# A four-layer graph kernel on one core: the passage from its second to its third layer reordered

## The chip, the cores and the metric

One core of one Trainium2 chip. The time is that of one execution on the device, in microseconds (us); less is better. Five engines work side by side, each through its own instructions in order: TensorE (PE, with its weight loads as PEld), VectorE (DVE), ScalarE (ACT), GpSimd (POOL), and SyncE (SP), which here only issues DMAs.

## The reference

Four graph layers over one adjacency matrix, each followed by a residual sum and a layer norm. Matters here are the second layer (attention over rows of `adj`, 16 tiles of 128 rows) and the third (attention from four dot products of each row, and two products with `adj`).

```python
x = _layernorm(x + _L0_gnn_ref(x, adj, L0_gnn_W, L0_gnn_b))
x = _layernorm(x + _L1_gnn_ref(x, adj, ...))
x = _layernorm(x + _L2_gnn_ref(x, adj, adj, ...))
x = _layernorm(x + _L3_gnn_ref(x, adj, L3_gnn_W, L3_gnn_b))

# L1: edge_att = softmax(where(adj > 0, h @ h.T, NEG_BIG), axis=1)
#     out = adj * (node_att * edge_att) @ (x @ weight) + bias
# L2: s_left, s_right, and the two gates' x part: four dot products of each row of x
scores = s_left[:, None] + s_right[None, :]
e = jnp.where(adj_a != 0, jnp.exp(-leaky_relu(scores, 0.01)), 0.0)
attn = e / (jnp.sum(e, axis=1, keepdims=True) + 1e-05)
x_a = attn @ h
x_b = adj_b @ (x @ W_gcnb) + b_gcnb
return sigmoid(attn_a * x_a + attn_b * x_b)
```

`x` is 2048 x 256, `adj` 2048 x 2048, all float32.

## The kernel before

Every fp32 product is made of three matmuls in a reduced fp32 format: each operand is split into a high part, a copy that ScalarE makes (`activation` with Copy), and a low part, which VectorE (or GpSimd) makes by subtracting the high part from the operand. The order of the work on each engine is written out by hand; the engines meet at semaphores alone, and an engine that waits holds everything behind it.

**Second layer.** `tile(t)`, for t up to 15 (`NT` = 16), handles 128 rows. TensorE makes scores (`score`) in PSUM, VectorE masks them (`mask`), ScalarE takes the exponent, VectorE multiplies by `adj` (`weight_rows`), TensorE turns the rows in four groups (`turn(t, g)`), ScalarE and VectorE copy out high and low parts of each group (`high(t, g)`, `low(t, g)`), and TensorE sums (`weigh(t, g)`; the last one raises `summed`). One tile later VectorE adds the result to the rows of X and takes their statistics (`take_rows`), GpSimd raises variance to -0.5 (`inverse_root`), VectorE normalises (`normalise_tile`). Then come the four dot products of the row that the third layer needs: GpSimd multiplies the rows by the four vectors of GW into `row_dots` (`multiply`, four instructions), ScalarE sums them (`sum_dots`). `row_dots` is one buffer, so `multiply(t)` waits until `sum_dots(t-1)` is done:

```python
def multiply(t):
    if t >= 1:
        pool.wait_ge(dots_taken, t * 4)
    pool.wait_ge(normed1, t + 1)
...
for t in range(NT - 2):
    inverse_root(t, t % 2)
    multiply(t)
```

**Third layer.** Four chunks of 512 columns, each in eight halves h of two row tiles; u counts the halves through the chunks. For the product with `adj` a half needs `high_half` (ScalarE) and `low_half` (VectorE calls it as `adj_low(u)`), then TensorE runs `adj(c, h)`. For the attention it needs `leak` (ScalarE, from `sleft` and the dot products), `exponent_half` (ScalarE), `masked_half` (VectorE, into EM), `add_z` (VectorE), `att_high_half` (ScalarE), `att_low_half` (VectorE), then `att(c, h)`. Both products need the features of all rows split (`split_high` on ScalarE into UH, `split_low` on VectorE into UL, four quarters). UH and UL are read by the second layer's last `weigh` too, so `split_high(0)` waits on `summed`. `sleft` comes from `left_diagonals(c)` (VectorE), `left_rows(c)` (TensorE), `copy_left(c)` (ScalarE). TensorE's order in chunk 0 is `adj` 0 to 3, then `att(0, h-4)` and `adj(0, h)` in turn for h from 4 to 7, then `left_rows(3)`, then `att` 4 to 7.

The raw halves of `adj` stand in a ring of eight tile slots. SyncE loads halves 0 to 3 as the second layer's last tiles leave it; then it waits on `rows_read1` for all 16 tiles (the first instruction of `take_rows(15)`), issues nine small loads for the weights, and only then loads half 4 and on, each once `half_low` and `att_masked` have counted the half whose slot it takes. SyncE's program isn't changed.

## Time and profile before

| | |
|---|---|
| median of 3 runs | 725.1 us (722.75 to 726.36) |
| the profiled execution | 726.43 us, its span 724.6 us |
| TensorE busy | 663.5 us, 92% of the span |
| VectorE busy | 604.1 us, 83% |
| ScalarE busy | 373.4 us, 52% |
| GpSimd busy | 194.2 us, 27% |

The span is what the trace covers; the time has some 1.8 us around it. Shares are averages over stages that have different limits, so the passage has to be read by itself. In the trace it lies from about 350 us (the last tile of the second layer) to about 420 us (the middle of the first chunk of the third).

### The profile page before, as it was taken

The page shows a single profiled execution, that of the slowest core. Times are in us where ns is not written, and L with a number is a line of the kernel's source. Part 1 is how long each engine was busy: PE and PEld are TensorE (multiplying, and loading weights), DVE is VectorE, ACT ScalarE, POOL GpSimd, SP SyncE. Part 2 cuts the span into 40 slices and gives each one's busy share as a digit, 9 for nine tenths or more (in the row PEclk, how much of TensorE's full clock was granted, in tenths as well). Part 3 has the DMA queues.
Part 4 walks back from the last instruction along what each step waited for, and adds up shares of the span by engine and source line. Part 5 has one row for each costly group of instructions (what it writes and reads, how often), then busy time and mean ns, then how long its engine had stood idle before and what let it go on. Part 6 is the DMA issues. An engine that isn't in the chain of part 4 may idle for free.

```text
span 724.6 us, 10577 instructions
## 1 busy us (share of the span) xinstructions
PE 663.5 (92%) x3952; PEld 584.0 (81%) x3952; DVE 604.1 (83%) x1072; ACT 373.4 (52%) x603; POOL 194.2 (27%) x176
## 2 busy tenths in 40 slices
PE   5589899999799999999886979999999999799994
PEld 4479899999799999999864758887887878588883
DVE  3788867989778989999979969899799798876673
ACT  2234334534535656656687589658668425234320
POOL 3753681106003333434285000000000024400000
PEclk9699999999899999999998999999999999899998
DMA  8992004000113131232222222212212163355501
GB/s 296 381 337 81 1 1 161 1 1 1 59 59 117 59 118 66 110 117 102 73 96 88 98 77 87 88 59 89 85 59 88 59 195 117 117 174 175 175 25 34
DMA packets 36482, 74.74 MB, mean 103 GB/s; under 512 B 3024, under 2 KB 9808, under 8 KB 34384
## 3 DMA queue, kind: packets, MB, share of 16 engines
q1 hardware_dynamic: 36432, 74.07, 29.5%
q8 instruction: 32, 0.52, 0.3%
q14 instruction: 18, 0.15, 0.1%
HBM read 71.96 MB, written 2.10 MB: 102 GB/s over the span
## 4 chain that ended last, share of the span: by engine, by line
PE 46%; DVE 26%; issue 5%; ACT 2%; POOL 2%; POOLq 0%; DVEq 0%; ACTq 0%
PE PS L157 13%; PE PS L737 8%; PE PS L1441 8%; PE PS L171 6%; PE PS L708 5%; PE PS L725 3%; DVE EL L1491 2%; DVE EM L1483 2%; DVE Zacc L1555 2%; DVE ring L901 2%; DVE ring L921 2%; PE PS L425 2%; DVE WL L912 2%; DVE stats L185 1%; DVE X L204 1%
## 5 line engine op out<-in xcount | busy, mean ns | idle before, releaser
L198 POOL TENSOR_TENSOR rstd<-rstd,mhalf 128x4 f32<-128x4 f32 x12 | 15.4, 1280 | 335.1 <-DVE rstd L193 335.1
L425 PE MATMUL PS<-UH,MH 128*128 128x256 f32 x256 | 76.1, 297 | 6.0 <-DVE ML L482 6.0
L1152 DVE TENSOR_TENSOR ML<-ring,MH 128x1024 fp32r<-128x1024 f32 x54 | 65.8, 1221 | 18.1 <-ACT MH L1236 17.5
L737 PE MATMUL PS<-UH,WH 128*128 128x256 f32 x256 | 76.2, 298 | 0.8 <-DVE WL L912 0.8
L803 ACT ACTIVATE WH<-PS 128x512 fp32r<-128x512 f32 x64 | 37.8, 593 | 74.9 <-PE PS L725 74.9
L425 PE MATMUL PS<-UH,ML 128*128 128x256 f32 x256 | 74.7, 292 | 0.0
L425 PE MATMUL PS<-UL,MH 128*128 128x256 f32 x256 | 74.6, 292 | 0.0
L737 PE MATMUL PS<-UH,WL 128*128 128x256 f32 x256 | 73.2, 286 | 0.0
L737 PE MATMUL PS<-UL,WH 128*128 128x256 f32 x256 | 73.2, 286 | 0.0
L869 POOL TENSOR_TENSOR row_dots<-X,GW 128x256 f32<-128x256 f32 x64 | 50.6, 821 | 47.5 <-DVE X L946 45.3
L1236 ACT ACTIVATE MH<-ring 128x1024 fp32r<-128x1024 f32 x32 | 33.9, 1060 | 54.5 <-PE PS L1441 45.3
L157 PE MATMUL PS<-MH,UH 128*128 128x512 f32 x128 | 52.3, 408 | 7.4 <-DVE ML L1152 4.8
L157 PE MATMUL PS<-EH,UH 128*128 128x512 f32 x128 | 54.5, 426 | 4.5 <-DVE EL L1491 4.5
L425 PEld LDWEIGHTS PS<-UH,MH 128*128 128x128 f32 x256 | 51.5, 201 | 7.1 <-issue 6.9
L352 ACT ACTIVATE MH<-A,dis 128x512 fp32r<-128x512 f32 x48 | 34.7, 723 | 43.4 <-PE PS L425 43.4
L1441 PE MATMUL PS<-MH,UH 128*128 128x512 f32 x128 | 52.0, 406 | 4.1 <-DVE UL L1182 4.1
L912 DVE TENSOR_TENSOR WL<-PS,WH 128x512 fp32r<-128x512 f32 x64 | 43.8, 687 | 10.8 <-ACT WH L803 10.7
L157 PE MATMUL PS<-EL,UH 128*128 128x512 f32 x128 | 52.4, 409 | 0.0
L157 PE MATMUL PS<-EH,UL 128*128 128x512 f32 x128 | 52.3, 409 | 0.0
L425 PEld LDWEIGHTS PS<-UL,MH 128*128 128x128 f32 x256 | 51.6, 202 | 0.3
L1441 PE MATMUL PS<-ML,UH 128*128 128x512 f32 x128 | 51.8, 405 | 0.0
L425 PEld LDWEIGHTS PS<-UH,ML 128*128 128x128 f32 x256 | 51.4, 201 | 0.0
(190 smaller groups left out, 2016.9 us busy)
## 6 DMA issues: line engine op xcount, KB each, us to landing
ring<-adjT SPq DMA_DIRECT2D x20, 1024.0 KB, 5.1
ring<-adj SPq DMA_DIRECT2D x16, 1024.0 KB, 4.7
ring<-adjT SPq DMA_DIRECT2D x32, 512.0 KB, 3.6
A<-adjT SPq DMA_DIRECT2D x12, 1024.0 KB, 14.3
X<-x SPq DMA_DIRECT2D x4, 512.0 KB, 11.6
out<-X SPq DMA_DIRECT2D x4, 512.0 KB, 5.4
bias<-b SPq DMA_DIRECT2D x3, 128.0 KB, 4.8
A<-W_saT SPq DMA_DIRECT2D x1, 256.0 KB, 3.3
```

The costliest lines, as they stand in the source:

```text
L157: last = pe.matmul(PS[:, bank + k, :], u[:, jt, fc], m, start=(jt == 0 and n == 0), stop=(jt == NT - 1 and n == 2))
L171: last = pe.matmul(out, t[:, k, j * P:j * P + P], w[:, k, :], start=(k == 0 and n == 0), stop=(k == DK - 1 and n == 2))
L352: act.activation(MH[:, n % SLOTS0, :], A[c][:, t, :], ACT.Copy, scale=dis[:, t:t + 1]).then_inc(high0, 1)
L425: last = pe.matmul(PS[:, 2 * c + i // 2, (i % 2) * D:(i % 2) * D + D], m[:, n % SLOTS0, cols], u[:, t, :], start=False, stop=(t == NT - 1 ...
L708: last = pe.matmul(PS[:, c, off:], a[:, k, rows], b[:, k, cols], start=(k == 0 and n == 0), stop=(k == DK - 1 and n == 2))
L737: last = pe.matmul(PS[:, 6 + t % 2, 0:D], w[:, jt, :], u[:, jt, :], start=(jt == 0 and n == 0), stop=(jt == NT - 1 and n == 2))
L803: act.activation(WH[:, UJ * g:UJ * g + UJ, :].rearrange("p t i -> p (t i)"), PS[:, 4 + g % 2, :], ACT.Copy).then_inc(turned_high, 1)
L869: pool.tensor_tensor(row_dots[:, g, :], X[:, t, :], GW[:, g, :], ALU.mult).then_inc(multiplied, 1)
L912: v.tensor_tensor(WL[:, w, :].rearrange("p t i -> p (t i)"), PS[:, 4 + g % 2, :], WH[:, w, :].rearrange("p t i -> p (t i)").bitcast(F32), ...
L1152: eng.tensor_tensor(ML2[:, h % HS, :, :], raw, MH2[:, h % HS, :, :].bitcast(F32), ALU.subtract).then_inc(half_low, 1)
L1236: act.activation(MH2[:, h % HS, :, :], ring[:, HJ * h:HJ * h + HJ, :], ACT.Copy)\
L1441: last = pe.matmul(PS[:, c * 2 + k, :], u[:, jt, fc], m[:, h % HS, r, :], start=(jt == 0 and n == 0), stop=(jt == NT - 1 and n == 2))
```

## The change

What it does, engine by engine. GpSimd loses its four `low_half` (halves 0 to 3), which VectorE now does; `inverse_root(15)` moves ahead of `multiply(14)`. ScalarE does the last tile's `high` copies ahead of the first ring copies, with `copy_left(0)`, `leak(0, 0)` and `exponent_half(0, 0)` between them; `split_high(0)` and `(1)` follow each other; `sum_dots(12)` to `sum_dots(15)` all move back; `high(0, 3)` to `high(0, 5)` move up. VectorE does `left_diagonals(0)` inside the last tile, `masked_half(0, 0)` before `normalise_tile(14)`, and `left_diagonals(3)` later. TensorE's and SyncE's orders stay.

```diff
@@ ScalarE, end of the second layer
             exponent(NT - 1, 1)
             high(NT - 2, 3)
-            sum_dots(act, NT - 4)
+            high(NT - 1, 0)
+            high(NT - 1, 1)
+            copy_left(act, 0)
+            leak(act, 0, 0)
+            high(NT - 1, 2)
+            exponent_half(act, 0, 0)
+            high(NT - 1, 3)
             high_half(act, 0, 0)
             high_half(act, 0, 1)
-            copy_left(act, 0)
-            for g in range(NU):
-                high(NT - 1, g)
@@ GpSimd
             inverse_root(NT - 2, 0)
-            low_half(pool, 0, 0, raw_half(0))
+            inverse_root(NT - 1, 1)
             multiply(NT - 2)
-            low_half(pool, 0, 1, raw_half(1))
-            inverse_root(NT - 1, 1)
-            low_half(pool, 0, 2, raw_half(2))
-            low_half(pool, 0, 3, raw_half(3))
             multiply(NT - 1)
@@ VectorE, tile(t)
                 if t < NT - 1:
                     mask_bias(t + 1, 1 - s, (t + 1) // 2)
+                else:
+                    left_diagonals(v, 0)
@@ VectorE, end of the second layer
-            left_diagonals(v, 0)
             tile(NT - 1)
+            low(NT - 1, 1, 0)
+            low(NT - 1, 1, 1)
             take_rows(NT - 2, 0)
-            for g in range(NU):
-                low(NT - 1, 1, g)
+            low(NT - 1, 1, 2)
+            left_diagonals(v, 1)
+            low(NT - 1, 1, 3)
+            masked_half(v, 0, 0)
+            low_half(v, 0, 0, raw_half(0))
+            left_diagonals(v, 2)
             normalise_tile(NT - 2, 0)
-            left_diagonals(v, 1)
-            left_diagonals(v, 2)
-            masked_half(v, 0, 0)
             split_low(v, 0, high2, features2)
+            low_half(v, 0, 1, raw_half(1))
             take_rows(NT - 1, 1)
             split_low(v, 1, high2, features2)
+            low_half(v, 0, 2, raw_half(2))
+            low_half(v, 0, 3, raw_half(3))
             normalise_tile(NT - 1, 1)
@@ ScalarE, third layer
-            leak(act, 0, 0)
-            sum_dots(act, NT - 3)
-            exponent_half(act, 0, 0)
-
-            act.wait_ge(summed, NT)
             split_high(act, 0, normed1, high2)
-            leak(act, 0, 1)
             split_high(act, 1, normed1, high2)
             high(0, 2)
+            leak(act, 0, 1)
+            high(0, 3)
             exponent_half(act, 0, 1)
             att_high_half(act, 0, 0)
-            high(0, 3)
+            sum_dots(act, NT - 4)
             split_high(act, 2, normed1, high2)
-            sum_dots(act, NT - 2)
             copy_left(act, 1)
             leak(act, 0, 2)
+            high(0, 4)
+            exponent_half(act, 0, 2)
             att_high_half(act, 0, 1)
-            exponent_half(act, 0, 2)
             split_high(act, 3, normed1, high2)
-            sum_dots(act, NT - 1)
+            sum_dots(act, NT - 3)
             copy_left(act, 2)
-            high(0, 4)
             leak(act, 0, 3)
+            high(0, 5)
+            exponent_half(act, 0, 3)
             att_high_half(act, 0, 2)
-            exponent_half(act, 0, 3)
+            sum_dots(act, NT - 2)
@@ ScalarE, slot(u): leak(u+2), att_high_half(u), high(u+3), exponent_half(u+2)
-                if u + 3 < NC * NH:
+                if u == 2:
+                    sum_dots(act, NT - 1)
+                elif u + 3 < NC * NH:
                     high((u + 3) // NH, (u + 3) % NH)
@@ VectorE, third layer
             masked_half(v, 0, 1)
+            split_low(v, 2, high2, features2)
+            att_low_half(v, 0, 0)
+            adj_low(4)
             add_z(0, 0)
-            att_low_half(v, 0, 0)
-            split_low(v, 2, high2, features2)
             masked_half(v, 0, 2)
+            split_low(v, 3, high2, features2)
+            att_low_half(v, 0, 1)
+            adj_low(5)
             add_z(0, 1)
-            att_low_half(v, 0, 1)
-            split_low(v, 3, high2, features2)
-            v.wait_ge(half_low, 4)
-            adj_low(4)
-            left_diagonals(v, 3)
@@ in its loop over u, from u = 3
-                adj_low(u + 2)
+                if u > 3:
+                    adj_low(u + 2)
+                if u == 4:
+                    v.wait_ge(dots_taken, 4 * NT)
+                    left_diagonals(v, 3)
```

The rest of the diff makes the waits explicit that the new order needs (`masked_half` waits on its ring half, `split_high` on `summed`).

The order of GpSimd from `multiply(13)` on, before: `row_dots` rows are `multiply` (one row with the waits, one for the other three instructions), `rstd` rows `inverse_root`, ML rows `low_half`.

```order
L869 TENSOR_TENSOR row_dots<-X,GW 128x256 [waits normed_1,dots_taken]
L869 TENSOR_TENSOR row_dots<-X,GW 128x256 x3
L860 TENSOR_TENSOR rstd<-rstd,mhalf 128x1 [waits var_1]
L1152 TENSOR_TENSOR ML<-ring,MH 128x1024 [waits half_high]
L869 TENSOR_TENSOR row_dots<-X,GW 128x256 [waits normed_1,dots_taken]
L869 TENSOR_TENSOR row_dots<-X,GW 128x256 x3
L1152 TENSOR_TENSOR ML<-ring,MH 128x1024 [waits half_high]
L860 TENSOR_TENSOR rstd<-rstd,mhalf 128x1 [waits var_1]
L1152 TENSOR_TENSOR ML<-ring,MH 128x1024 [waits half_high] x2
L869 TENSOR_TENSOR row_dots<-X,GW 128x256 [waits normed_1,dots_taken]
L869 TENSOR_TENSOR row_dots<-X,GW 128x256 x3
```

And with the change, from the same `multiply(13)`:

```order
L872 TENSOR_TENSOR row_dots<-X,GW 128x256 [waits normed_1,dots_taken]
L872 TENSOR_TENSOR row_dots<-X,GW 128x256 x3
L863 TENSOR_TENSOR rstd<-rstd,mhalf 128x1 [waits var_1] x2
L872 TENSOR_TENSOR row_dots<-X,GW 128x256 [waits normed_1,dots_taken]
L872 TENSOR_TENSOR row_dots<-X,GW 128x256 x3
L872 TENSOR_TENSOR row_dots<-X,GW 128x256 [waits normed_1,dots_taken]
L872 TENSOR_TENSOR row_dots<-X,GW 128x256 x3
```

The four `low_half` are gone, and both `inverse_root` stand together. They still stand behind `multiply(13)`, which waits on `dots_taken`, that is, on `sum_dots(12)`.

The order of ScalarE before, from the last `high(14, 3)`: the first two `row_dots` rows are `sum_dots(12)`, MH rows `high_half`, WH rows `high`, `ring<-sleft,dots` rows `leak`, the last row `exponent_half(0, 0)`.

```order
L803 ACTIVATE WH<-PS 128x512 [waits turned]
L788 ACTIVATE row_dots,dots<-row_dots 128x256 [waits multiplied]
L788 ACTIVATE row_dots,dots<-row_dots 128x256 x3
L1172 ACTIVATE MH<-ring 128x1024 [waits half_loaded0]
L1172 ACTIVATE MH<-ring 128x1024 [waits half_loaded1]
L1211 ACTIVATE sleft<-PS 128x512 [waits left_out]
L803 ACTIVATE WH<-PS 128x512 [waits turned] x4
L1193 ACTIVATE ring<-sleft,dots 128x512 [waits left_copied,dots_taken]
L1193 ACTIVATE ring<-sleft,dots 128x512
L788 ACTIVATE row_dots,dots<-row_dots 128x256 [waits multiplied]
L788 ACTIVATE row_dots,dots<-row_dots 128x256 x3
L1199 ACTIVATE ring<-ring 128x1024 [waits leaked]
```

With the change, from `high(15, 3)` on; UH rows are `split_high`, the EH row is `att_high_half(0, 0)`, and the two `row_dots` rows are again `sum_dots(12)`.

```order
L803 ACTIVATE WH<-PS 128x512 [waits turned]
L1178 ACTIVATE MH<-ring 128x1024 [waits half_loaded0]
L1178 ACTIVATE MH<-ring 128x1024 [waits half_loaded1]
L1185 ACTIVATE UH<-X 128x1024 [waits summed,normed_1] x2
L1178 ACTIVATE MH<-ring 128x1024 [waits half_loaded2]
L1201 ACTIVATE ring<-sleft,dots 128x512 [waits left_copied,dots_taken]
L1201 ACTIVATE ring<-sleft,dots 128x512
L1178 ACTIVATE MH<-ring 128x1024 [waits half_loaded3]
L1207 ACTIVATE ring<-ring 128x1024 [waits leaked]
L1215 ACTIVATE EH<-EM 128x1024 [waits att_masked]
L788 ACTIVATE row_dots,dots<-row_dots 128x256 [waits multiplied]
L788 ACTIVATE row_dots,dots<-row_dots 128x256 x3
```

`sum_dots(12)` stood right behind `high(14, 3)`; now it stands behind `split_high(0)`, which waits on `summed`, and behind seven more large ScalarE instructions.

The order of VectorE before, from `normalise_tile(14)` (the first row, `X<-X,mv,rstd`): RA rows are `left_diagonals`, EM `masked_half`, UL `split_low`, and the four rows from `X<-PS` to `rstd<-mv` are `take_rows(15)`.

```order
L1473 TENSOR_SCALAR RA<-ident,dots 128x128 [waits left_out]
L1473 TENSOR_SCALAR RA<-ident,dots 128x128 x3
L1483 SCALAR_TENSOR_TENSOR EM<-ring 128x1024 [waits exps]
L1182 TENSOR_TENSOR UL<-X,UH 128x1024 [waits high_2]
L934 SCALAR_TENSOR_TENSOR X<-PS,scale,X 128x256 [waits summed]
L937 BN_STATS stats<-X 128x6 [waits rows_read_1]
L939 BN_AGGR mv<-stats 128x2 [waits dve_steps]
L941 TENSOR_SCALAR rstd<-mv 128x1 [waits dve_steps]
L1182 TENSOR_TENSOR UL<-X,UH 128x1024 [waits high_2]
L946 TENSOR_SCALAR X<-X,mv,rstd 128x256 [waits roots_1]
L1483 SCALAR_TENSOR_TENSOR EM<-ring 128x1024 [waits exps]
L1552 COPY Zacc<-EM 128x1024 [waits att_masked]
```

With the change, from the last tile's last `low` (WL) on; ML rows are `low_half`.

```order
L1158 TENSOR_TENSOR ML<-ring,MH 128x1024 [waits half_high]
L1480 TENSOR_SCALAR RA<-ident,dots 128x128 [waits left_out]
L1480 TENSOR_SCALAR RA<-ident,dots 128x128 x3
L945 TENSOR_SCALAR X<-X,mv,rstd 128x256 [waits roots_1]
L1190 TENSOR_TENSOR UL<-X,UH 128x1024 [waits high_2]
L1158 TENSOR_TENSOR ML<-ring,MH 128x1024 [waits half_high]
L933 SCALAR_TENSOR_TENSOR X<-PS,scale,X 128x256 [waits summed]
L936 BN_STATS stats<-X 128x6 [waits rows_read_1]
L938 BN_AGGR mv<-stats 128x2 [waits dve_steps]
L940 TENSOR_SCALAR rstd<-mv 128x1 [waits dve_steps]
L1190 TENSOR_TENSOR UL<-X,UH 128x1024 [waits high_2]
L1158 TENSOR_TENSOR ML<-ring,MH 128x1024 [waits half_high] x2
```

`normalise_tile(14)` now stands behind `masked_half(0, 0)` and the first `low_half`, but still ahead of `split_low(0)`, of `take_rows(15)` and of everything that follows.

## Rows read from the trace of the kernel before

**Rows 1.** The page, part 1: busy time of each engine.

```profile
PE 663.5 (92%) x3952; PEld 584.0 (81%) x3952; DVE 604.1 (83%) x1072; ACT 373.4 (52%) x603; POOL 194.2 (27%) x176
```

**Rows 2.** The timeline of TensorE: start, duration, line, in brackets idle before.

```profile
372.14 1.88 PE L1338 MATMUL PS<-RA,ones 128*128 128x512 f32 x4
...
375.84 0.47 PE L157 MATMUL PS<-MH,UH 128*128 128x512 f32 x1 [1.82 <-DVE UL L1182]
...
396.79 0.79 PE L157 MATMUL PS<-MH,UH 128*128 128x512 f32 x1 [4.83 <-DVE ML L1152]
...
401.89 0.40 PE L157 MATMUL PS<-EH,UH 128*128 128x512 f32 x1
...
410.30 0.39 PE L157 MATMUL PS<-MH,UH 128*128 128x512 f32 x1
...
418.70 1.02 PE L1338 MATMUL PS<-RA,ones 128*128 128x512 f32 x2
```

**Rows 3.** Busy time, granted clock (PEclk), DMA share and GB/s by stretch.

```profile
396.80:401.20 4.40, 4.40 (x10) 3.45 (x11) 4.40 (x8) 4.40 (x7) 0.00 (x0) 0.50 0.29 84
```

**Rows 4.** The timeline of VectorE through the passage.

```profile
351.62 1.84 DVE L1473 TENSOR_SCALAR RA<-ident,dots 128x128 f32<-128x128 f32 x4
...
359.93 0.69 DVE L912 TENSOR_TENSOR WL<-PS,WH 128x512 fp32r<-128x512 f32 x1 [0.79 <-ACT WH L803]
...
368.66 0.69 DVE L912 TENSOR_TENSOR WL<-PS,WH 128x512 fp32r<-128x512 f32 x1 [1.18 <-ACT WH L803]
...
376.88 2.88 DVE L1182 TENSOR_TENSOR UL<-X,UH 128x1024 fp32r<-128x1024 f32 x1
380.20 2.47 DVE L946 TENSOR_SCALAR X<-X,mv,rstd 128x256 f32<-128x256 f32 x1 [0.44 <-POOL rstd L860]
...
396.65 0.86 DVE L1473 TENSOR_SCALAR RA<-ident,dots 128x128 f32<-128x128 f32 x4
397.44 1.21 DVE L1483 SCALAR_TENSOR_TENSOR EM<-ring 128x1024 f32<-128x1024 f32 x1
398.57 1.22 DVE L1555 TENSOR_TENSOR Zacc<-Zacc,EM 128x1024 f32<-128x1024 f32 x1
```

**Rows 5.** The timeline of GpSimd through the passage.

```profile
363.62 2.79 POOL L869 TENSOR_TENSOR row_dots<-X,GW 128x256 f32<-128x256 f32 x4 [3.85 <-DVE X L946]
366.36 0.55 POOL L860 TENSOR_TENSOR rstd<-rstd,mhalf 128x1 f32<-128x1 f32 x1
...
371.52 4.77 POOL L869 TENSOR_TENSOR row_dots<-X,GW 128x256 f32<-128x256 f32 x4 [2.22 <-ACT row_dots L788]
376.25 2.42 POOL L1152 TENSOR_TENSOR ML<-ring,MH 128x1024 fp32r<-128x1024 f32 x1
...
384.89 6.22 POOL L869 TENSOR_TENSOR row_dots<-X,GW 128x256 f32<-128x256 f32 x4
```

**Rows 6.** The timeline of ScalarE through the passage.

```profile
368.52 1.33 ACT L1193 ACTIVATE ring<-sleft,dots 128x512 f32<-128x512 f32 x2
369.74 0.41 ACT L788 ACTIVATE row_dots<-row_dots 128x256 f32<-128x256 f32 x1
...
371.35 1.04 ACT L1199 ACTIVATE ring<-ring 128x1024 f32<-128x1024 f32 x1
372.34 1.06 ACT L1177 ACTIVATE UH<-X 128x1024 fp32r<-128x1024 f32 x1
373.31 1.32 ACT L1193 ACTIVATE ring<-sleft,dots 128x512 f32<-128x512 f32 x2
...
419.75 0.60 ACT L1211 ACTIVATE sleft<-PS 128x512 f32<-128x512 f32 x1 [11.10 <-PE PS L1338]
```

**Rows 7.** SyncE's DMA queue: its timeline, and landing times of the ring loads (L1111).

```profile
376.18 0.37 SPq L146 DMA_DIRECT2D RE<-W_sa  x1
...
380.51 34.69 SPq L1111 DMA_DIRECT2D ring<-adjT  x7
...
DMA to landing us min/median/max: 3.5/3.6/5.7
```

More of the change, by code:

```diff
@@ L1175, in split_high @@
             act.wait_ge(normed, TC * q + TC)
+            if normed is normed1:
+                act.wait_ge(summed, NT)
             t = slice(UJ * q, UJ * q + UJ)
@@ L1478, in masked_half @@
             u = c * NH + h
+            v.wait_ge(half_loaded[h % HS], (c * 2 + h // HS) * 16 + 16)
             v.wait_ge(exps, u + 1)
```

## The prediction

> **What bounds the kernel now.** I read the page first, for the shares: TensorE is busy for 92% of the span [rows 1], so a change can win or lose only where TensorE waits. Then the timeline of TensorE through the passage, for those waits: the second layer's last sum ends as `left_rows` begins at 372.14, `adj(0, 0)` starts at 375.84 after a wait on UL (`split_low(0)`), and `adj(0, 4)` at 396.79 after a wait of 4.83 on ML, the half's low part [rows 2]. From there on TensorE runs without a gap to `left_rows(3)` at 418.70. The three products between 410.30 (`adj(0, 6)`) and 418.70 took 8.40, so one takes 2.80; the one that started at 396.79 took 5.10, until 401.89 [rows 2], because the granted clock stood at 0.50, the lower level (1.2 GHz), after that wait [rows 3]. A wait of this size costs its length and then 5.10 - 2.80 = 2.3 more.
>
> Behind 418.70 the next wait is ScalarE's: 11.10 on `copy_left(3)` until 419.75 [rows 6], so what follows is tied to `left_rows(3)`. **418.70 is my marker**: by as much as `left_rows(3)` comes later or sooner, the kernel's end does, if VectorE and ScalarE are ready for it. In the timelines of VectorE, GpSimd and ScalarE I then looked for what is late at each wait, and at SyncE's queue for the ring loads.
>
> **Unit prices.** VectorE, 128x1024: 397.44 to 398.57, 1.14 apart; four diagonals 396.65 to 397.44, 0.8 [rows 4]. ScalarE: an exponent or a copy of 128x1024 about 0.97 (371.35, 372.34, 373.31), a `leak` 1.22 (368.52 to 369.74), one `sum_dots` 1.6 (369.74 to 371.35) [rows 6]; copies of 128x512 I take at half a large one, 0.5. GpSimd: `multiply` 2.79, 4.77 or 6.22; `inverse_root` 0.55 where VectorE was quiet [rows 5]. SyncE: nine small loads from 376.18 to 380.51, 4.33; a ring load lands 3.6 after its issue [rows 7].
>
> **Part 1: the last tile, a gain.** `left_diagonals(0)` stood ahead of the last tile's masks with 1.84; now it stands where VectorE waited 0.79 at 359.93, and there it costs 0.8 [rows 4], so this tile's exponent and what hangs on it come 1.7 earlier. The last tile's `high` copies no longer queue behind two ring copies; `leak` and the exponent stand between them instead and cost about the same. I take 2.4 in all for the last sum: it ends at 369.8 instead of 372.1. Bounds: 1.7 (the diagonals alone) and 3.0 (with the wait of 1.18 at 368.66 [rows 4] halved).
>
> **Part 2: a loop through three engines, the loss.** The order of GpSimd shows `inverse_root(14)` behind `multiply(13)`, which waits on `sum_dots(12)`. Before, `sum_dots(12)` was long done, `multiply(13)` ran at 363.62 and the root at 366.36 [rows 5]. Now `sum_dots(12)` is behind `split_high(0)`, and so behind the last sum. On ScalarE from 369.9: two `split_high`, two `high`, one exponent, one `att_high_half`, six at 0.97, and a `leak` at 1.22 are 7.0, to 376.9; `sum_dots(12)` 1.6, to 378.5. GpSimd: `multiply(13)`, with VectorE idle, 2.8, then the root 0.55, to 381.9. VectorE stands all this time at `normalise_tile(14)`, which waits for that root, with `split_low(0)` behind it, which TensorE waits for. Normalise 0.4 and `split_low(0)` 1.14, to 383.5. **`adj(0, 0)` starts at 383.6, not 375.84: 7.8 later**, after an idle time of some 12.
>
> **Part 3: the same loop again, ahead of `adj(0, 6)`.** What of this reaches 418.70? TensorE has nine products (adj 0 to 5, att 0 to 2) ahead of `adj(0, 6)`: 9 x 2.80 + 2.3 for the clock, from 383.6 to 411.1. `adj(0, 6)` needs `adj_low(6)`:
> - VectorE: `low_half(0, 1)` 1.14 and the first instruction of `take_rows(15)`, 0.5: 385.1. Only then does SyncE issue its nine small loads (4.33), then half 4, landing 3.6 later: 393.0. ScalarE waits for it with `high(0, 4)`.
> - ScalarE from 393.0: four large instructions 3.9, `sum_dots(13)` 1.6, `copy_left(2)` 0.5, `leak` 1.22, three large 2.9, to 403.1; `sum_dots(14)` 1.6, to 404.7 (`multiply(14)` fits in the 4.6 between, since VectorE waits for `high(0, 5)` in a part of it).
> - `multiply(15)` can only start now. I take 4.77, since VectorE is busy at first and then waits: 409.5. `sum_dots(15)` 1.6, `exponent_half(0, 4)` 0.97: 412.1.
> - VectorE waits for that exponent with `masked_half(0, 4)`; then `add_z`, `att_low_half`, `adj_low(6)`: 4 x 1.14, to 416.7. ScalarE's `leak`, `att_high_half` and `high(0, 6)` beside it are 3.2, done at 415.3.
>
> **`adj(0, 6)` starts at 416.7 instead of 410.30 [rows 2]: +6.4.** TensorE was idle from 411.1, 5.6, longer than the 4.83 that brought the lower clock, so +2.3: +8.7 at `left_rows(3)`. By then (427.4) VectorE has 5 or 6 large instructions and the weights' split behind it, done near 426; it is next needed some 3 later, when `copy_left(3)`, a `leak` and `att_high_half` are through. So the rest moves as a block.
>
> **What the low parts cost on VectorE.** Four at 1.14 are 4.6. Beside GpSimd's work one `split_low` took 2.88 and a normalise 2.47 [rows 4], against 1.14 and about 0.4; those excesses, 1.7 and 2.1, go away with GpSimd's four instructions of 2.42 [rows 5]. This would be a gain where VectorE sets the pace, but in parts 2 and 3 VectorE waits: I cost both at nothing. If that cover were missing, it is a net of about nothing to -4.
>
> The Trainium skill has a rule for this (SBUF — State Buffer, section Who interferes with whom): a VectorE instruction with two SBUF inputs and a GpSimd instruction that reads SBUF block each other fully. The 2.88 beside 1.14 agrees, and by the rule alone the passage would gain the port time that four GpSimd instructions held. That is the first rival.
>
> **Sum.** 6.4 + 2.3 = +8.7. The profiled execution took 726.43, its span 724.6; it lies 1.3 above the median of 725.1. So it would read 735.1, and **the median 733.8**.
>
> **Rivals.**
> - *VectorE and the port set the pace (faster).* If `normalise_tile(14)` did not stand still, `adj(0, 0)` would start right behind the last sum and a `split_high` and `split_low`, 372.2. With no later wait, twelve products to `left_rows(3)` are 33.6, to 405.8: -12.9, a time of 712. With only the loop of part 3 left (it would let `adj(0, 6)` go near 406.7, with the clock penalty), it is -3.6 + 2.3 = -1.3: 724. For it speak the slow rows of VectorE beside GpSimd; against it the order of GpSimd, where the root can't pass `multiply(13)`. It decides only if `sum_dots(12)` came before the last sum, and ScalarE has it behind. Chance 0.05.
> - *The first wait alone counts (same).* If `multiply(15)` and the loads are quick, `adj(0, 6)` never waits: 383.6 + 33.6 + 2.3 = 419.5, +0.8, 725.9. It needs `adj_low(6)` by 411.1, 5.6 sooner than I have it; a `multiply` at 2.79 gives only 2.0. Chance 0.09.
> - *All three `multiply` are slow and the ring loads too.* `multiply(15)` at 6.22 is +1.4, a landing at 5.7 instead of 3.6 [rows 7] +2.1: +12.2, 737.3. Chance 0.06.
> - The forecast, with both waits: 0.80.
>
> **The numbers.** The forecast's low end: `multiply` at 2.79 (-2.0), no lower clock (-2.3), part 1 at 3.0 (-0.6): +3.8, 728.9. The high end is the third rival's 737.3. I give 728.5 to 738.0. What a measurement of this kernel can tell from no change is about 0.5%, 3.6. Faster by more than that 0.05, within it 0.11 (the second rival, and the forecast's lowest corner), slower 0.84.
>
> **What the profile after would show.** Right: VectorE idle for some 11 ahead of `normalise_tile(14)`, released by GpSimd's root; `multiply(13)` starting near 378.5, behind `sum_dots(12)`; `adj(0, 0)` near 383.6 at the lower clock; a second wait of 4 to 6 ahead of `adj(0, 6)`, its chain through `masked_half(0, 4)`, the exponent, `sum_dots(15)` and `multiply(15)`; `left_rows(3)` near 427.4; from there on the same distances as before. Wrong: `multiply(13)` before 372, or no wait ahead of `adj(0, 6)`, or a later stretch that gives the loss back.

## The result and the profile after

| | before | after |
|---|---|---|
| median | 724.03 us (4 runs, 722.75 to 726.36) | 733.82 us (4 runs, 732.15 to 737.24) |
| profiled execution, its span | 726.43, 724.6 | 737.24, 735.4 |

The ratio is 1.0138, with an interval of 1.0104 to 1.0173: the reordered kernel is slower by 1.4%, 9.8 us between the medians.

The page after, part 1, against [rows 1]:

```profile
PE 663.8 (90%) x3952; PEld 584.1 (79%) x3952; DVE 600.6 (82%) x1076; ACT 373.7 (51%) x603; POOL 183.9 (25%) x172
```

TensorE's busy time is the same as before (663.8 against 663.5) while the span is 10.8 longer: everything lost is idle time of TensorE. VectorE has four instructions more (x1076) and yet 3.5 less to do.

Two profiles don't begin at the same instant. In both, `multiply(12)` on GpSimd lies ahead of all that the change moves; it starts at 351.85 before and at 352.36 after. Below, "from `multiply(12)`" is a distance from that start, and such distances can be compared between kernels: `left_rows(3)`, the prediction's marker, lies at 66.85 before and at 76.94 after (+10.1); the end of the span lies at 372.75 and 383.04 (+10.3).

TensorE's timeline after, through the passage, against [rows 2] (start, duration, idle before in brackets):

```profile
370.64 1.88 PE L1345 MATMUL PS<-RA,ones 128*128 128x512 f32 x4
384.59 0.77 PE L157 MATMUL PS<-MH,UH 128*128 128x512 f32 x1 [12.07 <-DVE UL L1190]
...
410.50 0.50 PE L157 MATMUL PS<-EH,UH 128*128 128x512 f32 x1 [1.44 <-DVE EL L1499]
...
419.20 0.80 PE L157 MATMUL PS<-MH,UH 128*128 128x512 f32 x1 [5.62 <-DVE ML L1158]
...
423.70 0.39 PE L157 MATMUL PS<-EH,UH 128*128 128x512 f32 x1
...
429.30 1.02 PE L1345 MATMUL PS<-RA,ones 128*128 128x512 f32 x2
```

The second layer's last sum ends sooner (370.64 against 372.14). Then TensorE stands for 12.07 ahead of `adj(0, 0)`, runs, and stands again for 5.62 ahead of `adj(0, 6)`; the wait of 4.83 ahead of `adj(0, 4)` is gone. What `adj(0, 0)` waited for is in the timelines of GpSimd and VectorE, against [rows 4, 5]:

```profile
379.58 2.77 POOL L872 TENSOR_TENSOR row_dots<-X,GW 128x256 f32<-128x256 f32 x4 [21.06 <-ACT row_dots L788]
382.31 0.55 POOL L863 TENSOR_TENSOR rstd<-rstd,mhalf 128x1 f32<-128x1 f32 x1
...
399.87 4.72 POOL L872 TENSOR_TENSOR row_dots<-X,GW 128x256 f32<-128x256 f32 x4 [11.49 <-ACT row_dots L788]
406.41 5.32 POOL L872 TENSOR_TENSOR row_dots<-X,GW 128x256 f32<-128x256 f32 x4 [1.82 <-ACT row_dots L788]
```

```profile
382.90 0.41 DVE L945 TENSOR_SCALAR X<-X,mv,rstd 128x256 f32<-128x256 f32 x1 [11.74 <-POOL rstd L863]
383.23 1.22 DVE L1190 TENSOR_TENSOR UL<-X,UH 128x1024 fp32r<-128x1024 f32 x1
...
403.92 1.76 DVE L1563 TENSOR_TENSOR Zacc<-Zacc,EM 128x1024 f32<-128x1024 f32 x1
...
407.02 1.76 DVE L1563 TENSOR_TENSOR Zacc<-Zacc,EM 128x1024 f32<-128x1024 f32 x1
...
414.51 1.22 DVE L1491 SCALAR_TENSOR_TENSOR EM<-ring 128x1024 f32<-128x1024 f32 x1 [4.06 <-ACT ring L1207]
```

Read by their releasers, from the top: GpSimd's `multiply(13)` (379.58) stood 21.06 for `sum_dots(12)`; the root of tile 14 came directly behind it (382.31); VectorE's normalise stood 11.74 for the root; `split_low(0)` (383.23) and then TensorE followed. The second time, `multiply(15)` (406.41) stood for `sum_dots(14)`, and `masked_half(0, 4)` (414.51) 4.06 for the exponent that ScalarE does behind `sum_dots(15)`.

ScalarE's timeline between the two loops, against [rows 6]:

```profile
394.29 1.06 ACT L1178 ACTIVATE MH<-ring 128x1024 fp32r<-128x1024 f32 x1 [12.13 <-DMA ring<-adjT]
...
404.62 0.42 ACT L788 ACTIVATE row_dots<-row_dots 128x256 f32<-128x256 f32 x1 [0.27 <-POOL row_dots L872]
...
411.76 0.42 ACT L788 ACTIVATE row_dots<-row_dots 128x256 f32<-128x256 f32 x1 [4.20 <-POOL row_dots L872]
```

`high(0, 4)` stood 12.13 for its ring load, `sum_dots(14)` (404.62) came at the end of what followed, and `sum_dots(15)` (411.76) stood for `multiply(15)`.

The granted clock after, against [rows 3] (the last three numbers of a row are PEclk, DMA share and GB/s):

```profile
383.00:388.00 5.00, 3.41 (x8) 2.76 (x9) 4.90 (x9) 0.00 (x0) 1.08 (x1) 0.50 0.15 41
...
418.00:422.00 4.00, 2.80 (x7) 2.23 (x8) 4.00 (x8) 4.00 (x6) 0.00 (x0) 0.50 0.16 61
422.00:426.00 4.00, 4.00 (x17) 3.22 (x16) 3.93 (x7) 0.55 (x1) 0.00 (x0) 0.91 0.38 131
```

Behind each wait the clock stood at the lower level (0.50, 1.2 GHz). `adj(0, 6)` took 423.70 - 419.20 = 4.50 for a product of 2.80, so the clock cost 1.7. Behind `left_rows(3)` nothing changed: 305.9 to the end before, 306.1 after.

### The profile page after: what moved, and what is told of

The parts are those of the page before. It is cut to its first block, busy times and chain, and to the rows that moved or that the text cites. A ratio compares the mean times of both kernels' runs of the same rounds, so it can differ in the third digit from the quotient of the medians.

```text
span 735.4 us, 10612 instructions
## 1 busy us (share of the span) xinstructions
PE 663.8 (90%) x3952; PEld 584.1 (79%) x3952; DVE 600.6 (82%) x1076; ACT 373.7 (51%) x603; POOL 183.9 (25%) x172
## 4 chain that ended last, share of the span: by engine, by line
PE 46%; DVE 21%; issue 8%; ACT 3%; POOL 2%; POOLq 0%; DVEq 0%; ACTq 0%
PE PS L157 11%; PE PS L737 10%; PE PS L1448 8%; PE PS L171 5%; PE PS L708 5%; PE PS L725 3%; POOL row_dots L872 2%; DVE Zacc L1563 2%; PE PS L425 2%; DVE ring L900 1%; DVE WL L911 1%; DVE stats L185 1%; DVE EM L1491 1%; DVE EL L1499 1%; DVE X L204 1%
## 5 line engine op out<-in xcount | busy, mean ns | idle before, releaser
L1158 DVE TENSOR_TENSOR ML<-ring,MH 128x1024 fp32r<-128x1024 f32 x58 | 70.9, 1226 | 21.1 <-ACT MH L1244 17.5
L1448 PE MATMUL PS<-MH,UL 128*128 128x512 f32 x128 | 51.9, 405 | 0.0
L157 PE MATMUL PS<-MH,UL 128*128 128x512 f32 x128 | 51.7, 404 | 0.0
L157 PE MATMUL PS<-ML,UH 128*128 128x512 f32 x128 | 51.6, 403 | 0.0
L1448 PE MATMUL PS<-ML,UH 128*128 128x512 f32 x128 | 51.4, 402 | 0.0
```

The costliest lines, as they stand in the source:

```text
L157: last = pe.matmul(PS[:, bank + k, :], u[:, jt, fc], m, start=(jt == 0 and n == 0), stop=(jt == NT - 1 and n == 2))
L1158: eng.tensor_tensor(ML2[:, h % HS, :, :], raw, MH2[:, h % HS, :, :].bitcast(F32), ALU.subtract).then_inc(half_low, 1)
L1448: last = pe.matmul(PS[:, c * 2 + k, :], u[:, jt, fc], m[:, h % HS, r, :], start=(jt == 0 and n == 0), stop=(jt == NT - 1 and n == 2))
```

## The experiments

**The theory**: the loss is a loop through three engines, `sum_dots(12)` (ScalarE) to `multiply(13)` and `inverse_root(14)` (GpSimd) to `normalise_tile(14)` and `split_low(0)` (VectorE), and then the same hand-over of the one buffer `row_dots` again, ahead of `adj(0, 6)`. **The rivals**: the four low parts overload VectorE, or the shared access to SBUF; the late ring load of half 4 leads the second wait.

Both kernels and the twelve of the experiments in one table; the ratios are to the runs of the kernel before on the same chip; "marker" and "end" are counted from `multiply(12)`, the waits are TensorE's. Medians and ratios are over all runs of a kernel; waits, marker and end are those of its one profiled execution, and executions of one kernel differ: 25 of the kernel before on one chip took 719.85 to 727.83, mostly the longer the lower their mean granted clock (0.978 to 0.961). b4 changes nothing ahead of the end of the first chunk, and its marker still lies 0.8 sooner than before's.

| kernel | median | ratio to before (interval) | ahead of `adj(0, 0)` | ahead of `adj(0, 6)` | marker | end |
|---|---|---|---|---|---|---|
| before | 723.87 to 725.44 | 1 | 1.82 | none (`adj(0, 4)`: 4.83) | 66.85 | 372.75 |
| after | 733.82 | 1.0138 (1.0104 to 1.0173) | 12.07 | 5.62 | 76.94 | 383.04 |
| a1, `sum_dots(12)` back | 722.68 | 0.9968 (0.9941 to 0.9995) | 0.84 | 4.29 | 65.86 | 368.91 |
| a2, root first | 725.01 | 1.0020 (0.9993 to 1.0046) | 0.84 | 4.93 | 68.33 | 375.83 |
| a3, two buffers | 715.59 | 0.9870 (0.9836 to 0.9905) | 0.84 | 1.68 | 59.21 | 363.61 |
| a4, a3 and a1 | 715.51 | 0.9862 (0.9819 to 0.9904) | 0.84 | 1.69 | 59.08 | 363.45 |
| a6, ring load first | 735.97 | 1.0157 (1.0118 to 1.0196) | 12.08 | 4.94 | 75.41 | 382.78 |
| b1, low parts alone | 727.86 | 1.0047 (1.0022 to 1.0072) | 3.49 | none (`adj(0, 4)`: 5.91) | 69.55 | 375.46 |
| b2, before, two buffers | 725.01 | 1.0004 (0.9981 to 1.0027) | 1.24 | none (`adj(0, 4)`: 3.66) | 66.46 | 372.46 |
| b3, last tile alone | 723.98 | 0.9988 (0.9959 to 1.0017) | 2.75 | none (`adj(0, 4)`: 4.82) | 66.09 | 372.03 |
| b4, before, chunk order | 718.40 | 0.9903 (0.9872 to 0.9933) | 1.82 | none (`adj(0, 4)`: 4.82) | 66.08 | 366.57 |
| c1, a4, marker moved | 715.12 | 0.9868 (0.9826 to 0.9910) | 0.84 | 1.78 | moved | 362.54 |
| c2, c1, load first | 715.13 | 0.9877 (0.9832 to 0.9922) | 0.84 | 1.70 | moved | 362.40 |
| c3, c2, chunk order | 708.29 | 0.9763 (0.9729 to 0.9796) | 0.84 | 1.69 | moved | 356.80 |

### The first loop: a1 and a2

a1 undoes one line of the change, a2 takes the other way out of the loop and leaves that line:

```diff
             high(NT - 2, 3)
+            sum_dots(act, NT - 4)
             high(NT - 1, 0)
...
-            sum_dots(act, NT - 4)
             split_high(act, 2, normed1, high2)
```

```diff
-            for t in range(NT - 2):
+            for t in range(NT - 3):
                 inverse_root(t, t % 2)
                 multiply(t)
+            inverse_root(NT - 3, 1)
             inverse_root(NT - 2, 0)
+            multiply(NT - 3)
```

> The changed kernel with sum_dots(12) back right behind high(14, 3), all else as changed. Theory (the loop sum_dots(12) - multiply(13) - inverse_root(14) - normalise_tile(14) costs the start of adj(0, 0)): the wait of 12.1 ahead of adj(0, 0) shrinks to about 1, adj(0, 0) starts near 373.3 instead of 384.6; the second loop stays, adj(0, 6) near 407.7 with a wait of about 8 ahead of it; left_rows(3) near 418, 11.3 sooner than in the changed kernel: time about 722.5, level with the kernel before or 1 to 2 under it. Rival (VectorE is overloaded by the four low parts and by multiply in the third layer): only what is not VectorE's comes back, at most 3 us, about 731.

> The changed kernel with GpSimd's inverse_root(14) ahead of multiply(13), sum_dots(12) left late. Theory: as in the run before, normalise_tile(14) no longer waits and adj(0, 0) starts near 373.3, though multiply(13) still starts at 379.5; now it meets a busy VectorE and costs it about 2, so left_rows(3) comes near 419, time about 723.5. Rival (it is the late sum_dots(12) and multiply(13) themselves that cost, not the root behind them): no gain over the changed kernel, 734. Rival (VectorE overloaded): 731 or more.

GpSimd's timeline in a1, then in a2:

```profile
362.02 2.81 POOL L873 TENSOR_TENSOR row_dots<-X,GW 128x256 f32<-128x256 f32 x4 [3.86 <-DVE X L946]
365.44 0.55 POOL L864 TENSOR_TENSOR rstd<-rstd,mhalf 128x1 f32<-128x1 f32 x1 [0.62 <-DVE rstd L941]
```

```profile
363.82 0.55 POOL L863 TENSOR_TENSOR rstd<-rstd,mhalf 128x1 f32<-128x1 f32 x1 [7.28 <-DVE rstd L942]
377.63 2.83 POOL L872 TENSOR_TENSOR row_dots<-X,GW 128x256 f32<-128x256 f32 x4 [13.27 <-ACT row_dots L788]
```

In a2 `multiply(13)` is as late as after the change (377.63), but the root no longer stands behind it, and TensorE's wait of 12.07 is 0.84 all the same. With a1 the multiply itself is early. Two edits that share nothing but the loop both remove the wait, and the medians fall by 11.1 us (a1) and 8.8 us (a2), each on another chip than the changed kernel's, where the change had lost 9.8; the ratios fall by 1.7 and 1.2 points, where it had lost 1.4. The first loop is shown. The second wait is still there in both, 4.3 and 4.9 ahead of `adj(0, 6)`; a1 has one of 2.97 ahead of `att(0, 2)` too.

### The second loop: a3 and a4

a3 gives `row_dots` a second buffer, so that `multiply(t)` waits for `sum_dots(t-2)`; a4 is a3 with a1's edit.

```diff
+            sb(lay, "pad", [P, 1496])
+            row_dots2 = sb(lay, "row_dots2", [P, 4, D])
...
-                if t >= 1:
-                    pool.wait_ge(dots_taken, t * 4)
+                if t >= 2:
+                    pool.wait_ge(dots_taken, (t - 1) * 4)
```

In `multiply` and `sum_dots` the edit then picks the buffer by t % 2; `pad` only places the new one.

> The changed kernel with two buffers for row_dots, so that multiply(t) waits for sum_dots(t-2). ScalarE's order as changed. Theory: both loops open. multiply(13) no longer waits for sum_dots(12), adj(0, 0) near 373.3; multiply(15) runs beside ScalarE's other work from about 388, exponent_half(0, 4) ends near 398, adj(0, 6) near 403; left_rows(3) near 412, 17.5 sooner than changed: 716. Rival (after the first wait is gone the rest is bound by VectorE): no better than the run with sum_dots(12) put back, about 722.5.

> Two buffers for row_dots and sum_dots(12) put back. Theory: multiply(13) and multiply(14) run early, multiply(15) from about 388, one sum_dots less on ScalarE in the third layer: adj(0, 6) near 401.5, left_rows(3) near 410.3, 19 sooner than changed: about 715. Rival as for two buffers alone: 722.5.

TensorE's timeline in a3:

```profile
371.31 0.47 PE L157 MATMUL PS<-MH,UH 128*128 128x512 f32 x1 [0.84 <-DVE UL L1195]
...
400.99 0.50 PE L157 MATMUL PS<-MH,UH 128*128 128x512 f32 x1 [1.68 <-DVE ML L1163]
...
409.50 1.02 PE L1350 MATMUL PS<-RA,ones 128*128 128x512 f32 x2
```

One edit shrinks both waits, to 0.84 and 1.68, and behind the 1.68 no clock was lost: 409.50 - 400.99 = 8.51 for three products, against 8.40 before. The new order with two buffers is 1.3% faster than the kernel before, 18 us faster than the same order with one. With the first loop gone, a1's edit on top (a4) changes nothing, as it should. Between a1 and a4 the buffer is the only difference, and the marker comes 6.8 sooner (59.08 against 65.86): the second loop is shown too. The order by itself wasn't what cost; it cost together with the single buffer under it.

b2 asks whether the second buffer helps by itself, in the order of before.

> The kernel before with two buffers for row_dots and nothing of the change. Theory (the buffer pays because the changed order puts the sums late; in the order before, multiply(14) waits only 2.2 for sum_dots(13)): multiply(14) starts 1.8 sooner, and GpSimd's chain behind it; adj(0, 4) up to 1.8 sooner: 722. Rival (two buffers are worth their 17 to 18 in any order): 707 to 716.

It measured no change (1.0004), where 1.8 sooner was forecast. The diagonals on VectorE's timeline, in the kernel before and then in b2, and GpSimd's timeline in b2:

```profile
369.58 1.66 DVE L1473 TENSOR_SCALAR RA<-ident,dots 128x128 f32<-128x128 f32 x8
```

```profile
368.48 5.75 DVE L1478 TENSOR_SCALAR RA<-ident,dots 128x128 f32<-128x128 f32 x8
```

```profile
368.71 2.94 POOL L874 TENSOR_TENSOR row_dots<-X,GW 128x256 f32<-128x256 f32 x4 [0.53 <-DVE X L951]
371.60 2.36 POOL L1157 TENSOR_TENSOR ML<-ring,MH 128x1024 fp32r<-128x1024 f32 x1
```

`multiply(14)` did come sooner, by 2.8 (1.7 from `multiply(12)`), and so fell upon the diagonals: the same eight took 5.75, where they had taken 1.66 with GpSimd quiet. TensorE stood 2.23 for them, a wait that the table doesn't show, and `adj(0, 0)` came 1.9 later than before (25.91 against 23.99 from `multiply(12)`), `adj(0, 4)` 0.3 later. The time won on one side was lost on the other.

### The parts of the change by themselves: b3 and b1

b3 is the kernel before with the last tile's part alone: `left_diagonals(0)` inside the tile, two of VectorE's last `low` ahead of `take_rows(14)`, and on ScalarE

```diff
             sum_dots(act, NT - 4)
+            high(NT - 1, 0)
+            high(NT - 1, 1)
+            copy_left(act, 0)
             high_half(act, 0, 0)
+            high(NT - 1, 2)
+            high(NT - 1, 3)
```

> The kernel before with the change's last-tile part alone: left_diagonals(0) inside the last tile, the last high copies ahead of the ring copies. Theory: the last sum ends 2 sooner (near 370.1), but leak(0, 0), sum_dots(13) and the exponent still stand ahead of split_high(0) on ScalarE, which starts near 372.3 as before: no gain, 724, within 1. Rival (the 2.0 is a gain by itself): 722.

The last sum came sooner (`left_rows(0)` at 18.29 from `multiply(12)`, before 20.29), and no change of the time could be measured (0.9959 to 1.0017). Of the 2.0, 0.9 went into the wait for UL, 2.75 instead of 1.82; 1.1 was still there at `adj(0, 4)`, behind the same wait of 4.82, and 0.8 at the marker, which is as much as two executions differ by. So a gain of up to 1 us isn't excluded, and 2 us, the rival, is not seen: a gain ahead of a wait that another engine sets is in part lost to it.

b1 is the kernel before with the low parts alone:

```diff
-            low_half(pool, 0, 0, raw_half(0))
             multiply(NT - 2)
-            low_half(pool, 0, 1, raw_half(1))
...
             masked_half(v, 0, 0)
+            low_half(v, 0, 0, raw_half(0))
             split_low(v, 0, high2, features2)
+            low_half(v, 0, 1, raw_half(1))
```

> The kernel before with one part of the change alone: the four low parts on VectorE, all else as before. Theory (VectorE's four more instructions cost what the freed port gives back): split_low(0) and adj(0, 0) about 1 later, near 377, normalise and the next mask at full speed again; multiply(15) still meets a busy VectorE; adj(0, 4) within 1 of before. Time 724, within 1.5 of the kernel before. Rival (the port is the bound): VectorE is freed of some 5, adj(0, 4) starts 3 to 5 sooner: 720. Rival (VectorE is the bound by its own work): 4.6 slower, 728.

I was wrong here: it is slower, by 0.2 to 0.7%. One part is plain queueing: `split_low(0)` stands behind a low part, and `adj(0, 0)` waits 3.49. The other I hadn't seen coming. GpSimd's timeline, VectorE's beside it, and ScalarE's behind it:

```profile
383.84 11.05 POOL L869 TENSOR_TENSOR row_dots<-X,GW 128x256 f32<-128x256 f32 x4 [2.34 <-DVE X L942]
```

```profile
383.61 1.22 DVE L1483 SCALAR_TENSOR_TENSOR EM<-ring 128x1024 f32<-128x1024 f32 x1
...
385.35 1.22 DVE L1491 TENSOR_TENSOR EL<-EM,EH 128x1024 fp32r<-128x1024 f32 x1
...
391.02 1.22 DVE L1182 TENSOR_TENSOR UL<-X,UH 128x1024 fp32r<-128x1024 f32 x1
398.08 1.22 DVE L1152 TENSOR_TENSOR ML<-ring,MH 128x1024 fp32r<-128x1024 f32 x1 [5.84 <-ACT MH L1172]
```

```profile
394.92 0.42 ACT L788 ACTIVATE row_dots<-row_dots 128x256 f32<-128x256 f32 x1 [7.10 <-POOL row_dots L869]
```

`multiply(15)` took 11.05 where a `multiply` takes 2.8 alone. VectorE ran without a gap from 383.61 to 392.2, each instruction at its usual length; GpSimd got through once VectorE stopped. ScalarE stood 7.10 for it, with `high(0, 4)` queued behind, then VectorE 5.84, and TensorE 5.91 ahead of `adj(0, 4)`. So the rival (VectorE and the shared access) is real in the order of before: the low parts are worth 0.5% there, in the queueing and in this together, which no run takes apart. As the cause of the 1.4% it is refuted: a3 keeps the four low parts on VectorE and is 1.3% faster than before.

The Trainium skill (SBUF — State Buffer, section Who interferes with whom) has a VectorE instruction with two SBUF inputs and a GpSimd instruction that reads SBUF exclude each other. The 11.05 agrees, and the runs show two forms of it: in b1 GpSimd was held out and VectorE unharmed; in the changed kernel both were slower, with VectorE's instruction at 1.76 instead of 1.22 (407.02) beside `multiply(15)` at 5.32 (and one of 1.76 at 403.92 beside `multiply(14)` at 4.72). Which of the two comes about no run here settles: both `multiply(15)` began in the middle of a `masked_half` of VectorE.

### The ring load: a6 and c2

In the prediction's part 3 half 4 lands late because SyncE issues nine small loads first. a6 puts the ring load ahead of them and of the wait for `take_rows(15)`:

```diff
+            load(0, HS)
             sp.wait_ge(job_act, len(jobs))
...
             load_all(sp, plan, w2_loaded)
-            for h in range(HS, NH):
+            for h in range(HS + 1, NH):
```

> The changed kernel with SyncE loading ring half 4 ahead of the nine small weight loads and of the wait for the last rows. Theory (the second loop is entered through this load: ScalarE waited 12.1 for it until 394.3): the first wait stays, adj(0, 0) at 384.6; high(0, 4) runs near 382, sum_dots(13) near 393.6 and multiply(15) near 402.4 instead of 406.4, adj(0, 6) near 415, its wait down to 1 to 2 and no lower clock behind it: 5 to 6 sooner than changed, 728. Rival (only the length of the three multiply in turn sets the second wait, the load is covered): no change, 733.8.

Nothing was gained (735.97; from `multiply(12)` the end is 0.3 sooner), where 5 to 6 were forecast. ScalarE's timeline shows why:

```profile
387.46 1.06 ACT L1179 ACTIVATE MH<-ring 128x1024 fp32r<-128x1024 f32 x1 [7.22 <-PE PS L157]
```

`high(0, 4)` now waits for `adj(0, 0)` to leave its buffer, at 387.46, where it waited for the DMA until 394.29 after the change. From `multiply(12)` it is 4.9 sooner and `adj(0, 6)` 2.5 sooner: `multiply(14)` now took 5.93 instead of 4.72, and `multiply(15)` 6.04 instead of 5.32. The marker is 1.5 sooner, and 1.3 came back behind it (307.37 from the marker to the end, against 306.1; the first chunk behind it took 49.1 against 47.86); between single executions this can be chance. So the late load did lead the chain in part 3, by 2.5, and no run shows a gain of time by a faster load. c2, the same edit on c1, changed nothing either (715.13 against 715.12).

> The run with two buffers, sum_dots(12) put back and left_rows(3) early, and half 4 loaded ahead of the small loads. Theory: ScalarE's wait of 2.1 for the load goes, but VectorE is by now the slower one: 0.7 to 1 sooner than without it, about 712. Rival (ScalarE's chain still sets the pace): 2.1 sooner, 710.5.

### What later stages give back: c1, b4, c3

c1 is a4 with `left_rows(3)`, on which ScalarE waits with `copy_left(3)`, ahead of `att(0, 3)`:

```diff
             for h in range(4, NH):
+                if h == NH - 1:
+                    left_rows(pe, 3)
                 att(0, h - 4)
                 adj(0, h)
-            left_rows(pe, 3)
```

> The run with two buffers and sum_dots(12) put back, and left_rows(3) two products earlier on TensorE, ahead of att(0, 3). Theory: ScalarE waits 6.3 for left_rows(3) there, and VectorE 2.7 behind it with att_low_half(0, 5); with left_rows(3) near 404.5 instead of 410.2 VectorE's 2.7 goes, then it is bound by its own instructions: 2.7 sooner, 712.8. Rival (these waits are off the path, TensorE's order sets the end): no change, 715.5.

The median didn't move (715.12, for 712.8 forecast). The first chunk did: its first copy out (the high part of its result, TAH) came 5.5 sooner, 67.33 from `multiply(12)` instead of 72.85. Busy time by chunk, from one such copy to the next, in a4 and then in c1 (the last three numbers: PEclk, DMA share, GB/s):

```profile
424.00:473.20 49.20, 47.60 (x225) 39.57 (x226) 45.27 (x63) 36.65 (x47) 0.00 (x0) 0.97 0.25 86
473.20:526.52 53.32, 51.64 (x249) 42.71 (x248) 50.53 (x78) 37.01 (x46) 2.04 (x1) 1.00 0.23 79
```

```profile
419.69:470.36 50.67, 48.47 (x235) 39.98 (x234) 47.99 (x66) 36.89 (x47) 0.00 (x0) 1.00 0.26 84
470.36:525.24 54.88, 53.20 (x249) 43.84 (x248) 50.62 (x78) 37.12 (x47) 2.04 (x1) 0.97 0.23 77
```

The next three chunks took 1.5 longer each (the third like the second), 4.6 in all. In the first of them it isn't the clock; in the other two TensorE's matmuls are the same, and at 0.97 they are busy for 1.6 more. c2 has the same lengths, 50.66, 54.88 and 54.86. "The rest moves as a block" held for the changed kernel and not here. Why the first of these chunks is longer isn't shown. In the other two the place where the clock falls is behind a wait for TEL, a low part that VectorE makes; in the timeline of TensorE in the kernel before, and then in a1:

```profile
499.40 0.39 PE L171 MATMUL PS<-SaH,TEH 128*128 128x256 f32 x1 [1.62 <-DVE TEL L1500]
```

```profile
498.60 0.39 PE L171 MATMUL PS<-SaH,TEH 128*128 128x256 f32 x1 [1.68 <-DVE TEL L1508]
```

Both of the longer chunks have such a wait, and it is as long where the chunk takes 53.3 as where it takes 54.8. b4 and c3 take it away: TensorE does a product ahead of the rows that need TEL.

```diff
                 adj(c, 2)
+                adj(c, 3)
                 rows(c - 1, 0)
                 att(c, 0)
-                adj(c, 3)
```

> The kernel before, with adj(c, 3) ahead of the rows of the chunk before in chunks 1 to 3 (TensorE's order only). Theory (the wait of 1.6 on TEL in chunks 1 and 2 is what lets the granted clock fall there, so that a chunk takes 54.8 instead of 53.3): the wait shrinks to about 1 ahead of adj(c, 3), the clock stays at its upper level, chunks 1 and 2 take 52.5 to 53.3: 3 to 4 sooner, 721. Rival (VectorE, which has no idle time in the first half of a chunk, sets the pace and the clock's fall costs only what would be waited anyway): no change, 724.5.

> The same TensorE order in chunks 1 to 3, in the run with two buffers, sum_dots(12) put back, left_rows(3) early and half 4 loaded first. Theory: the 5.5 that left_rows(3) early had won up to the first chunk's end, and that longer chunks with a lower clock gave back, stay: 709 to 711. Rival (VectorE sets the pace): 715, as without it.

The second of these chunks before, and in b4:

```profile
480.30:535.11 54.81, 53.19 (x249) 43.85 (x248) 50.57 (x78) 37.12 (x47) 1.98 (x1) 0.97 0.22 77
```

```profile
479.89:531.25 51.36, 51.36 (x249) 42.63 (x248) 50.37 (x78) 36.91 (x47) 1.98 (x1) 1.00 0.25 82
```

54.81 became 51.36, and TensorE is busy for all of it: 1.62 of wait and 1.83 that its matmuls had taken at the lower clock. Two chunks of this make -6.9; one more at 49.23 instead of 47.84 gives 1.4 back; and 0.8 came ahead of the first copy, where the edit changes nothing: 6.2 between the two profiles, 7.0 between the medians, twice the 3 to 4 that were forecast. c3 adds the same edit to c2: 708.29, 0.9763 of the kernel before, the best version of the study. Its median is 6.8 under c2's. Between the profiles it is 5.6: the two chunks at 54.88 and 54.86 take 51.36 now, 7.0 together, and the first one took 52.02 instead of 50.66.

## Why the prediction came out as it did

The mechanism was the one forecast, and the agreement of the time (733.82 for 733.8) is luck in part. Against the median of 724.03 the loss is 9.8, and 8.7 was forecast on a median of 725.1: two misses of 1.1 cancel. Profile against profile it forecast 735.1 and 737.24 came. Point by point, with the trace's later start of 0.5 taken off:

- **Part 1**, a gain of 2.4: measured 2.0 (370.64), within its bounds. b3 shows it alone as well (18.29 against 20.29), and also that little or nothing of it reaches the end without the rest.
- **Part 2**, the first loop: right in each link and its price. `sum_dots(12)` ended at 378.9 (forecast 378.5), `adj(0, 0)` started 8.2 later than before (forecast 7.8). Shown by a1 and a2.
- **Part 3**, the second loop: the chain came as written down, ring load, `sum_dots(13)`, `sum_dots(14)`, `multiply(15)`, exponent, `masked_half(0, 4)`. **Its sum was mis-sized: `adj(0, 6)` +6.4, measured +8.4.** Of the 2.0 missing, 0.8 was there when `high(0, 4)` ran (394.29 for 393.0; 0.5 of it from part 2), another 0.4 by the start of `multiply(15)` (406.41 for 404.7), most of it because `multiply(14)` ended 0.27 too late for ScalarE; 0.55 is `multiply(15)` itself (5.32 for 4.77), and the last 0.2 lies behind it. The 4.77 was `multiply(14)`'s row of before; no row of before had this pair of neighbours. A wait of 1.44 ahead of `att(0, 2)` wasn't foreseen; `adj(0, 6)` was set by VectorE's chain and not by it.
- **The clock**, +2.3: measured 1.7 in `adj(0, 6)` and 1.9 in `adj(0, 0)` (4.70 for a product of 2.80). One row gave the 2.3, and the price isn't fixed: behind the same wait of 4.82 or 4.83 `adj(0, 4)` took 5.10 in the kernel before, 4.35 in b4 and 5.29 in b3. So 2.0 too little and 0.6 too much: +8.4 + 1.7 = +10.1 at `left_rows(3)`, for +8.7.
- **The rest moves as a block**: 306.1 for 305.9, right here. That it need not be so is shown by c1 and c2, where 5.5 won by the first chunk's end reached no median. In a1's profile the second and third chunk took 53.3 each instead of 54.8; whether that is a1's or that execution's isn't known.
- **The low parts at nothing**, "a net of about nothing to -4" if the cover were missing: the sign was wrong. b1 has them alone and is 0.5% slower, for the queueing ahead of `adj(0, 0)` and the 11.05 of `multiply(15)`, neither of which the bound took in.
- **The rivals.** "VectorE and the port set the pace" would have been 712 without both waits. With both loops cut by one buffer the same order measured 715.59, with a wait of 1.68 left: its size was about right, the thing that stood in its way was the loop. "The first wait alone counts" fell with the 5.62. Of the third, `multiply(15)` was neither at its quick nor at its slow end.

What stays open: why the wait for TEL, equal to 0.1, is followed by the lower clock in some profiles and not in others. With one profile of each kernel the record can't tell whether the kernel decides it or the execution; the scatter of the kernel before, and of a2 (722.6 to 728.9, mean granted clock 0.971 to 0.961), would fit the second. The gains of 1.3% and more (a3, a4, c1 to c3) don't hang on it, nor does the loss of the change. Open too is which of the two forms the contention of VectorE and GpSimd takes.

## What to carry to other kernels

When an instruction is moved behind a wait, follow not what needs it but what is queued behind the one that needs it, on that one's engine: here TensorE stood for 12 us because of a root that had nothing to do with the sums it was queued behind. A single buffer that two engines hand to and fro turns every delay of one into a delay of both; try the second buffer before the new order is judged, and judge the buffer with the new order, since neither won anything by itself. And count a gain at the end: what comes further on can take it back (c1), and a wait removed there can be worth more (c3).

## What the runs showed of the hardware that was not expected

- A `multiply` of 2.8 took 11.05 in b1, beside VectorE instructions that weren't lengthened at all; after the change it took 5.32, beside VectorE instructions of 1.76 instead of 1.22.
- Eight diagonals (128x128, one tensor and a scalar each) took 5.75 beside GpSimd's `multiply` and a low part, in b2, and 1.66 in the kernel before.
- Behind a wait of 4.82 or 4.83 the first product of 2.80 took 4.35, 5.10 or 5.29 in three kernels (b4, before, b3), at the same place of the program.
- The same wait of 1.6 to 1.7 was followed by the lower clock before and by none in a1. TensorE's row just behind the wait, before and then in a1:

```profile
501.00:503.00 2.00, 2.00 (x6) 1.52 (x6) 2.00 (x3) 2.00 (x3) 0.00 (x0) 0.50 0.54 194
```

```profile
500.00:502.00 2.00, 2.00 (x11) 1.58 (x10) 2.00 (x3) 2.00 (x3) 0.00 (x0) 1.00 0.42 148
```

Six matmuls in 2 us at 0.50, eleven at 1.00. Between the two profiles, this is worth 3 us of the 3.8 by which a1 ends sooner than before; between the medians on one chip it is 1.2.
